# Second attention: where the blocks of weighted sums and the copies of finished sums stand

## The chip, the cores and the metric

One core of a Trainium2 chip runs the whole program. The metric is the device time of one execution in microseconds. The kernel before takes 1193.09 us (median of three runs, 1193.07 to 1196.52).

## The reference, cut to what matters

The program is one transformer layer: modulation, a first attention with 16 heads of 64 over 2 x 1024 tokens, a second attention, and a mixture of eight experts. Only the second attention is touched. Each batch entry is projected to 16 query heads and 4 key and value heads of width 8, rotary factors are applied, and then:

```python
scores = jnp.einsum('bqhd,bkhd->bhqk', q, k) * scale
causal = jnp.tril(jnp.ones((S, S), dtype=bool))
scores = jnp.where(causal[None, None], scores, jnp.finfo(scores.dtype).min)
probs = jax.nn.softmax(scores, axis=-1)
attn = jnp.einsum('bhqk,bkhd->bqhd', probs, v).reshape(B, S, NH * HD)
```

(In the reference `B` is 1 per call; the kernel handles both entries.)

## The kernel before, in words

The program is written by hand, engine by engine. Each engine has its own list of instructions and runs it in that order; engines meet only at counting semaphores. So the order is what the Python loops emit.

The second attention is a loop over eight heads-of-work `J` (two batch entries times four query heads of every key group; all four key groups are computed together), and in each over twelve steps. Steps 0 to 3 belong to the first 512 queries (`c` = 0), steps 4 to 11 to the second 512 (`c` = 1); a step is one tile of 128 keys. At steps 0 to 3 and 8 to 11 the tile crosses the causal diagonal and the widths are 512, 384, 256, 128 columns; steps 4 to 7 are 512 wide.

What a step holds on each engine:

- TensorE (PE): score matmuls of two halves `hh`, four matmuls in all, into two buffers of `SC` (line 1652). They wait for the exponentials of the step before, half by half (line 1646 and those below). Between and behind them stand the pieces of work for the *next* head, which finds the row maxima (lines 1487 and 1490): four pieces at steps 0 and 4 to 8, three at steps 1 and 9, two at steps 2, 3, 10 and 11. A piece goes into one of three banks (`MX` twice, `XP`). Then come the step's side events (`BESIDE`): turning of the next heads' queries (line 1420), turning of finished sums (line 1497), and in some heads one-off work. Pieces and events take the three banks in turn: each must wait until the reader of the use three back is done (`claim`). At the end of every odd step stands a block of weighted sums: `weigh2` (line 1633) for two earlier steps, eight matmuls into `PV`.
- ScalarE (ACT): two exponentials per step (line 735) from `SC` into one of four weight buffers; the copies out of `XP` or `MX` that the side events need (lines 602, 606); and the copy of finished sums `sums2_out` from `PV` to `OE` (line 714), twice per head.
- VectorE (DVE): reduces each piece of maxima (lines 984 and 988), stacks queries for coming heads (lines 971 to 973 and 791), joins the maxima (line 996), and divides the finished sums (lines 1005, 791).
- GpSimd (POOL): sets the masked corner of the diagonal tiles to zero (line 466), two instructions per diagonal step. `weigh2` waits for them.

`weigh2` of steps 0 and 4 waits until the sums before have been copied from `PV`. An exponential waits for `weigh2` of four steps earlier, since that frees its weight buffer. The last head has no pieces of maxima; DVE splits expert weights beside it.

Of the kernel before, what the change touches and what calls it, by code (L numbers as in the profile page):

```python
# [99 lines left out]
def rows(c, kt):  # L100
    off = max(0, kt * 128 - c * CH)
    return off, CH - off
# [51 lines left out]
def build(nc, a_x, Wq, bq, Wk, bk, Wv, bv, Wo, bo, ln1, ln2, wqkv, wo, gate, w13, w2, cin, wmod, rope, out):  # L154
    with ExitStack() as ctx:
# [157 lines left out]
        def weights_of(J, step):  # L313

            return PX0[step] if J == 0 and step in PX0 else PX[step % 4]
# [182 lines left out]
        def _(act):  # L498
# [174 lines left out]
            def beside(kind, n, c):  # L673
                if kind == "qa":
                    q_turned(n, c, bank((kind, n, c)))
                if kind == "qb":
                    q_with_max(n, c, bank((kind, n, c)))
                if kind == "norm3":
                    turned3(n)
                if kind == "kt":  # L680
                    act.wait_ge(s["kz1"], 4)
                    act.wait_ge(s["kT"], 2 * n + c + 1)
                    keys_turned(n, c, bank((kind, n, c)))
                if kind == "aot":
                    act.wait_ge(s["aoT"], 2 * n + c + 1)
                    act.activation(AOT[:, c * CH:(c + 1) * CH], bank((kind, n, c)), ACT.Copy).then_inc(s["aoTc"], 1)
                if kind == "h4":
                    act.wait_ge(s["h4T"], 2 * n + c + 1)
                    act.activation(HH[n][:, c * CH:(c + 1) * CH], bank((kind, n, c)), ACT.Copy, scale=lns[:, 1:2]).then_inc(s["h4Tc"], 1)
# [20 lines left out]
            def sums2_out(J, c):  # L710
                act.wait_ge(s["pv2"], J * PV2 + (4 if c == 0 else 12))
                if J * 2 + c:
                    act.wait_ge(s["ovt"], J * 2 + c)
                act.activation(OV, PV[:, :], ACT.Copy).then_inc(s["ov"], 1)

            for J in range(HEADS):
                for step in range(FSTEPS):
                    c, kt = step // 4 and 1, step if step < 4 else step - 4
                    off, _ = rows(c, kt)
                    if step == 6:  # L720
                        sums2_out(J, 0)
                    for hh in range(2):
                        n = J * ST2 + 2 * step + hh
                        act.wait_ge(s["main2"], n + 1)
                        if J * PV2 + step >= 4:
                            act.wait_ge(s["pv2"], J * PV2 + step - 3)
                        if J == 0 and step < 2:
                            act.wait_ge(s["pv"], UNITS * STEPS - 2 + 2 * step)
                            act.wait_ge(s["sum"], UNITS * ADDS - 2 + 2 * step)
                        if J == 0 and step == 2:  # L730
                            act.wait_ge(s["opb"], 3)
                            act.wait_ge(s["kT"], 2)
                        if J == 0 and step == 6:
                            act.wait_ge(s["opb"], 4)
                        act.activation(weights_of(J, step)[:, 2 * hh:2 * hh + 2, off:CH], SC[:, n % 2, :, off:CH],  # L735
                                       ACT.Exp, scale=HD ** -0.5).then_inc(s["exp2"], 1)
                    for kind, n, c in BESIDE.get((J, step), []):
                        beside(kind, n, c)
                    if (J, step) == (0, 1):
                        inverse(UNITS - 1)  # L740
                    if (J, step) == (0, 4):
                        out_a(3)
                    if J and step == 2:
                        sums2_out(J - 1, 1)
                    if J == 1 and step == 1:
                        inverse_root(9, HALF)
                    if J == 1 and step == 3:
                        norm2(3)
                    if J == 1 and step == 5:
                        squares(3)  # L750
                    if J == 1 and step == 6:
                        inverse_root(10, HALF)
                    if J == 1 and step == 7:
                        norm3(3)
                    if (J, step) in ((6, 8), (6, 11)):
                        squares4(0, step // 11)
                    if J == 7 and step == 1:
                        inverse_root(11, NT)
                    if J == 7 and step in (3, 4):
                        norm4(0, step - 3)  # L760
# [480 lines left out]
        def _(pe):  # L1241
# [395 lines left out]
            for J in range(HEADS):  # L1637
                b = J // HPG
                for step in range(FSTEPS):
                    c, kt = step // 4 and 1, step if step < 4 else step - 4  # L1640
                    off, _ = rows(c, kt)
                    if step in (0, 4):
                        pe.wait_ge(s["qtb"], 2 * J + c + 1)
                    some = maxima_beside(J, step)
                    for hh in range(2):
                        n = J * ST2 + 2 * step + hh
                        if n >= 2:
                            pe.wait_ge(s["exp2"], n - 1)
                        else:
                            pe.wait_ge(s["exp"], UNITS * STEPS)  # L1650
                        for g in (2 * hh, 2 * hh + 1):
                            ins = mm(SC[:, n % 2, g % 2, off:CH], KT[b][g][:, kt * 128:(kt + 1) * 128],  # L1652
                                     QTB[J % 2][:, c * CH + off:(c + 1) * CH], start=True, stop=True)
                        ins.then_inc(s["main2"], 1)
                        half = (len(some) + 1) // 2
                        max_pieces(some[half:] if hh else some[:half])
                    for event in BESIDE.get((J, step), []):
                        claim(event)
                        beside(*event)
                    if (J, step) == (0, 1):  # L1660
                        pe.wait_ge(s["norm"], last)
                        denominators(last)
                    if (J, step) == (0, 4):
                        pe.wait_ge(s["norm"], UNITS)
                        out_part(3, 0)
                    if step % 2:
                        for pvi in (step - 3, step - 2):
                            if pvi >= 0:
                                weigh2(J, pvi)
                            elif J:  # L1670
                                weigh2(J - 1, PV2 + pvi)
# [96 lines left out]
```

## Time and profile before

| what | value |
|---|---|
| median of 3 runs | 1193.09 us |
| profiled execution | 1193.11 us, span 1191.4 us |
| first attention and what precedes it | 0 to 733.8 us of the span |
| second attention | 733.8 to about 1023.8 us |
| experts | from there to the end |
| busy over the span: PE, DVE, ACT, POOL | 96%, 65%, 51%, 52% |
| granted TensorE clock | 0.989 of full speed |

The profiled execution lies 1.7 us above its span; that part lies outside the recorded instructions. Times in rows are microseconds from the span's start.

### The profile page before, as it was taken

What the parts mean: (1) busy time and instruction counts of PE and PEld (TensorE: products, weight loads), DVE (VectorE), ACT (ScalarE), POOL (GpSimd) and SP (SyncE); (2) the same over time, 40 slices, a digit from 0 to 9 for tenths busy, and PEclk for the clock granted to TensorE, in tenths of its full rate; (3) what the DMA queues carried; (4) which work ended last, traced back from release to release, by engine and by line L of the source; (5) the groups of instructions that cost most, each with busy time, mean ns of one, the idle gap of its engine ahead of it and who ended that gap; (6) DMA issues with size and microseconds to landing.
All of it is one profiled execution on the core that took longest, in us unless ns stands there. A gap on an engine that the chain in (4) does not pass through costs nothing.

```text
span 1191.4 us, 18281 instructions
## 1 busy us (share of the span) xinstructions
PE 1146.0 (96%) x6792; PEld 653.3 (55%) x6792; DVE 777.5 (65%) x1392; ACT 603.1 (51%) x874; POOL 624.2 (52%) x458
## 2 busy tenths in 40 slices
PE   5899999999999999999999998999999998999997
PEld 3445444444544445454444444566665664788886
DVE  6766666557666566766567757687877774566655
ACT  2255555444555445555445644476666668443221
POOL 1388887678897778988778864233211112100000
PEclk9699999999999999999999999999999999999999
DMA  6000000000000000000000000000000000000000
GB/s 202 1 1 2 1 1 1 1 1 1 2 1 1 1 1 2 1 1 2 1 1 2 1 1 1 1 1 2 1 1 1 1 2 1 2 1 1 18 1 18
DMA packets 9335, 8.35 MB, mean 7 GB/s; under 512 B 3104, under 2 KB 8736, under 8 KB 8992
## 3 DMA queue, kind: packets, MB, share of 16 engines
q1 hardware_dynamic: 9248, 7.19, 1.9%
q8 instruction: 54, 0.88, 0.3%
q14 instruction: 33, 0.27, 0.1%
HBM read 6.01 MB, written 1.05 MB: 6 GB/s over the span
## 4 chain that ended last, share of the span: by engine, by line
PE 85%; DVE 7%; issue 4%; ACT 3%; POOL 0%; DMA 0%; SPq 0%; DVEq 0%; ACTq 0%
PE SC L1396 19%; PE PV L1407 19%; PE MX L1370 7%; PE PV L1633 6%; PE MX L1707 5%; PE SC L1652 5%; PE MX L1487 4%; PE XP L1353 3%; PE XP L1414 3%; PE XP L1276 2%; PE SC L1695 2%; DVE MC L909 2%; PE SC L1697 2%; PE SC L1696 2%; DVE M L988 2%
## 5 line engine op out<-in xcount | busy, mean ns | idle before, releaser
L455 POOL TENSOR_TENSOR TS<-TS,P 128x1024 f32<-128x1024 f32 x192 | 456.8, 2379 | 90.3 <-ACT P L569 69.9
L909 DVE TENSOR_REDUCE MC<-MX 128x2 f32<-128x1024 f32 x246 | 301.1, 1224 | 159.8 <-PE MX L1370 156.5
L569 ACT ACTIVATE P<-SC 128x1024 f32<-128x1024 f32 x256 | 249.0, 1024 | 211.7 <-PE SC L1396 206.4
L1407 PE MATMUL PV<-P,V 128*64 128x512 f32 x1024 | 247.9, 602 | 0.0
L1396 PE MATMUL SC<-QHL,KK 64*128 64x512 f32 x1024 | 165.0, 400 | 0.0
L1407 PEld LDWEIGHTS PV<-P,V 128*64 128x64 f32 x1024 | 64.2, 136 | 115.5 <-issue 90.4
L1370 PE MATMUL MX<-KK,QHL 64*128 64x512 f32 x492 | 112.9, 454 | 7.3 <-DVE MC L909 6.4
L466 POOL TENSOR_SCALAR_AFFINE_SELECT P<-P 128x256 f32<-128x256 f32 x64 | 26.1, 408 | 178.4 <-ACT P L735 178.3
L735 ACT ACTIVATE P<-SC 128x1024 f32<-128x1024 f32 (+1 forms) x96 | 88.6, 953 | 57.8 <-PE SC L1652 57.6
L1396 PEld LDWEIGHTS SC<-QHL,KK 64*128 64x128 f32 x1024 | 94.1, 186 | 39.5 <-issue 24.0
L452 POOL TENSOR_TENSOR TS<-P 128x1024 f32<-128x1024 f32 x32 | 75.8, 2369 | 70.6 <-ACT P L569 70.6
L988 DVE TENSOR_REDUCE M<-MX 128x1 f32<-128x512 f32 (+2 forms) x128 | 83.7, 683 | 36.9 <-PE MX L1490 18.3
L1370 PEld LDWEIGHTS MX<-KK,QHL 64*128 64x128 f32 x492 | 46.8, 186 | 106.0 <-DVE MC L909 60.6
L1396 PE MATMUL SC<-QHL,KL 64*128 64x512 f32 x512 | 101.2, 391 | 0.0
L1396 PE MATMUL SC<-MWB,OM 64*128 64x512 f32 x512 | 101.0, 390 | 0.0
L771 ACT ACTIVATE P<-SC 128x512 f32<-128x512 f32 x64 | 38.3, 598 | 106.5 <-PE SC L1697 106.3
L791 DVE TENSOR_TENSOR P<-P,SC 128x512 f32<-128x512 f32 x64 | 43.9, 685 | 57.7 <-ACT P L771 57.5
L735 ACT ACTIVATE AT<-SC 128x512 f32<-128x512 f32 (+2 forms) x96 | 61.2, 671 | 24.3 <-PE SC L1652 23.1
L1707 PEld LDWEIGHTS MX<-W2T,P 128*128 128x128 f32 x512 | 60.2, 191 | 12.9 <-DVE P L791 12.2
L1707 PE MATMUL MX<-W2T,P 128*128 128x128 f32 x512 | 64.8, 280 | 2.0 <-DVE P L791 1.4
L577 ACT ACTIVATE QHL<-XP,bqs 128x512 fp32r<-128x512 f32 x31 | 21.4, 689 | 86.6 <-PE XP L1353 86.6
L984 DVE CUSTOM_DVE_ANT_0 TS<-MX,tri 128x384 f32<-128x384 f32 (+1 forms) x74 | 44.5, 617 | 17.3 <-PE MX L1487 16.8
(288 smaller groups left out, 1710.0 us busy)
## 6 DMA issues: line engine op xcount, KB each, us to landing
W13T<-in_L_ffn_w SPq DMA_DIRECT2D x1, 2048.0 KB, 8.0
X<-in_L_attn_x SPq DMA_DIRECT2D x2, 512.0 KB, 5.6
W2T<-in_L_ffn_w SPq DMA_DIRECT2D x1, 1024.0 KB, 9.9
MWB<-MR SPq DMA_DIRECT2D x64, 2.0 KB
out<-AT SPq DMA_DIRECT2D x4, 256.0 KB, 2.3
wqs<-in_L_attn_Wq SPq DMA_DIRECT2D x1, 512.0 KB, 4.2
wos<-in_L_attn_Wo SPq DMA_DIRECT2D x1, 512.0 KB, 5.4
AT<-in_L_wmod SPq DMA_DIRECT2D x1, 384.0 KB, 4.4
```

The source lines that it names most:

```text
L452: pool.tensor_tensor(TS[:, U % 2, :], buf1(0), buf1(1), ALU.add).then_inc(s["sum"], 1)
L455: pool.tensor_tensor(TS[:, U % 2, :], TS[:, U % 2, :], buf1(kt), ALU.add).then_inc(s["sum"], 1)
L569: act.activation(buf1(kt), SCW[:, kt % 2, :], ACT.Exp, scale=DK ** -0.5).then_inc(s["exp"], 1)
L735: act.activation(weights_of(J, step)[:, 2 * hh:2 * hh + 2, off:CH], SC[:, n % 2, :, off:CH], ACT.Exp, scale=HD ** -0.5).then_inc(s["exp2"], 1)
L909: dve.tensor_reduce(MC[:, i % 2, :, i // 2], place(T, i), AX_X, ALU.max).then_inc(s["mred"], 1)
L988: ins = dve.tensor_reduce(M2[:, t, g:g + groups, k], src.rearrange("p (g q) -> p g q", g=groups), AX_X, ALU.max)
L1370: ins = mm(o[:, h, :], QH[T % QBUFS][own, t * 128:(t + 1) * 128], KK[b][own, kc * CH:(kc + 1) * CH], start=True, stop=True)
L1396: ins = mm(SC[:, kt % 2, h, :], k, q[own, :], start=(term == 0), stop=(term == 3))
L1407: ins = mm(PV[64 * h:64 * h + 64, :], V1[b][:, kt, :], buf1(kt)[:, h * CH:(h + 1) * CH], start=(kt == 0), stop=(kt == NT - 1))
L1633: ins = mm(PV[32 * g:32 * g + 32, off:CH], V2[b][:, kt, g, :], weights_of(J, pvi)[:, g, off:CH], start=(kt == 0), stop=(kt == 4 * c + 3))
L1652: ins = mm(SC[:, n % 2, g % 2, off:CH], KT[b][g][:, kt * 128:(kt + 1) * 128], QTB[J % 2][:, c * CH + off:(c + 1) * CH], start=True, stop=True)
L1707: ins = mm(MX[:, c, t * 128:(t + 1) * 128], G[:, c, f, t * 128:(t + 1) * 128], W2T[:, e, f * D:(f + 1) * D], start=(f == 0), stop=(f == 1))
```

## The change

Two things move; nothing is added or removed.

- PE: the block of weighted sums stands at the end of even steps instead of odd ones. At odd step s it held steps s-3 and s-2; at even step s it now holds s-2 and s-1. So the pairs (10, 11 of the head before), (0, 1), (2, 3), (4, 5), (6, 7), (8, 9) stood at steps 1, 3, 5, 7, 9, 11 and now stand at 0, 2, 4, 6, 8, 10. The last pair of the last head follows step 11 in both.
- ACT: the copy of a head's first half of sums stood ahead of the exponentials of step 6 and now stands ahead of those of step 5. The copy of the second half stood behind the exponentials and the side copies of step 2 of the next head, and now stands ahead of the exponentials of step 1.

```diff
-                    if step == 6:
+                    if step == 5:
                         sums2_out(J, 0)
+                    if J and step == 1:
+                        sums2_out(J - 1, 1)
...
-                    if J and step == 2:
-                        sums2_out(J - 1, 1)
...
-                    if step % 2:
-                        for pvi in (step - 3, step - 2):
+                    if step % 2 == 0:
+                        for pvi in (step - 2, step - 1):
                             if pvi >= 0:
                                 weigh2(J, pvi)
                             elif J:
```

The lists of DVE and POOL are the same in both kernels. PE in head 3, steps 2 and 3, before (`SC` are scores, `MX` and `XP` with `QTA` pieces, with `QSJ` a turn of queries, with `OE` the turn of finished sums, `PV` the block):

```order
L1652 MATMUL SC<-QTS,KK 128x256
L1652 MATMUL SC<-QTS,KL 128x256
L1487 MATMUL XP<-KK,QTA 128x512
L1652 MATMUL SC<-QTS,QHL 128x256 x2
L1487 MATMUL MX<-KL,QTA 128x512
L1420 MATMUL MX<-ident,QSJ 128x128 x4
L1652 MATMUL SC<-QTS,KK 128x128
L1652 MATMUL SC<-QTS,KL 128x128
L1487 MATMUL XP<-QHL,QTA 128x512
L1652 MATMUL SC<-QTS,QHL 128x128 x2
L1487 MATMUL MX<-QHL,QTA 128x512
L1497 MATMUL MX<-ident,OE 128x128 x4
```

And the same place after, from the last piece of step 2 on:

```order
L1487 MATMUL MX<-KL,QTA 128x512
L1420 MATMUL MX<-ident,QSJ 128x128 x4
L1633 MATMUL PV<-P,V 32x512 x4
L1633 MATMUL PV<-P,V 32x384 x4
L1652 MATMUL SC<-QTS,KK 128x128
L1652 MATMUL SC<-QTS,KL 128x128
L1487 MATMUL XP<-QHL,QTA 128x512
L1652 MATMUL SC<-QTS,QHL 128x128 x2
L1487 MATMUL MX<-QHL,QTA 128x512
L1497 MATMUL MX<-ident,OE 128x128 x4
```

The block of pair (0, 1) moved from behind the turn of the finished sums to behind the turn of the queries, and nothing stands between the turn of the sums and step 4 now.

PE in head 2, steps 9 and 10, before (`MX<-ident,AT` is the turn of the second batch entry's keys, once in the program):

```order
L1487 MATMUL XP<-QHL,QTA 128x512
L1420 MATMUL MX<-ident,AT 128x128 x4
L1633 MATMUL PV<-AT,V 32x512 x8
L1652 MATMUL SC<-MWB,KK 128x256
L1652 MATMUL SC<-MWB,KL 128x256
L1487 MATMUL MX<-KK,QTA 128x512
L1652 MATMUL SC<-MWB,QHL 128x256 x2
L1487 MATMUL XP<-KL,QTA 128x512
L1420 MATMUL MX<-ident,AT 128x128 x4
```

and after:

```order
L1487 MATMUL XP<-QHL,QTA 128x512
L1420 MATMUL MX<-ident,AT 128x128 x4
L1652 MATMUL SC<-MWB,KK 128x256
L1652 MATMUL SC<-MWB,KL 128x256
L1487 MATMUL MX<-KK,QTA 128x512
L1652 MATMUL SC<-MWB,QHL 128x256 x2
L1487 MATMUL XP<-KL,QTA 128x512
L1420 MATMUL MX<-ident,AT 128x128 x4
L1633 MATMUL PV<-P,V 32x512 x4
L1633 MATMUL PV<-P,V 32x384 x4
```

The block that stood between the two turns of keys is gone from there.

ACT in the same head, before:

```order
L735 ACTIVATE P<-SC 128x1024 x2
L606 ACTIVATE MWB<-MX 128x512
L735 ACTIVATE P<-SC 128x2x384 x2
L735 ACTIVATE AT<-SC 128x2x256 x2
L602 ACTIVATE QTA<-MX 128x512
L714 ACTIVATE OE<-PV 128x512
L735 ACTIVATE AT<-SC 128x2x128 x2
```

and after:

```order
L737 ACTIVATE P<-SC 128x1024 x2
L606 ACTIVATE MWB<-MX 128x512
L714 ACTIVATE OE<-PV 128x512
L737 ACTIVATE P<-SC 128x2x384 x2
L737 ACTIVATE AT<-SC 128x2x256 x2
L602 ACTIVATE QTA<-MX 128x512
L737 ACTIVATE AT<-SC 128x2x128 x2
```

The copy `OE<-PV` moved past the exponentials of steps 1 and 2 and one side copy.

## Rows read from the trace of the kernel before

**Rows 1.** Table of stretches; busy time of each engine, granted clock, DMA.

```profile
core 0: us, PE busy (x) PEld busy (x) DVE busy (x) ACT busy (x) POOL busy (x), PEclk, DMA share, GB/s
...
842.00:878.00 36.00, 35.35 (x236) 22.35 (x235) 28.73 (x75) 24.85 (x35) 6.43 (x16) 1.00 0.00 1
...
988.00:1024.50 36.50, 31.22 (x233) 17.15 (x232) 14.35 (x60) 26.93 (x53) 9.37 (x25) 1.00 0.00 1
sum 290.70, PE 278.16 PEld 169.30 DVE 201.52 ACT 189.61 POOL 65.81; mean PE 34.77 PEld 21.16 DVE 25.19 ACT 23.70 POOL 8.23
```

**Rows 2.** Timeline of PE, heads 2 to 4: start, length, what.

```profile
816.92 0.50 PE L1652 MATMUL SC<-MWB,KK 128*128 128x512 f32 x1
...
852.21 0.50 PE L1652 MATMUL SC<-QTS,KK 128*128 128x512 f32 x1
...
857.77 0.39 PE L1652 MATMUL SC<-QTS,KK 128*128 128x256 f32 x1
...
858.81 0.60 PE L1420 MATMUL MX<-ident,QSJ 128*128 128x128 f32 x4
...
859.91 0.49 PE L1487 MATMUL MX<-QHL,QTA 128*128 128x512 f32 x1
860.68 0.63 PE L1497 MATMUL MX<-ident,OE 128*128 128x128 f32 x4 [0.28 <-ACT OE L714]
861.24 1.71 PE L1633 MATMUL PV<-P,V 128*32 128x512 f32 x16
862.88 0.50 PE L1652 MATMUL SC<-QTS,KK 128*128 128x512 f32 x1
...
873.67 0.49 PE L1487 MATMUL MX<-QHL,QTA 128*128 128x512 f32 x1
874.26 0.44 PE L1487 MATMUL MX<-KK,QTA 128*128 128x384 f32 x1
874.63 1.92 PE L1633 MATMUL PV<-P,V 128*32 128x512 f32 x16
876.49 0.50 PE L1652 MATMUL SC<-QTS,KK 128*128 128x512 f32 x1
...
886.46 0.50 PE L1652 MATMUL SC<-MWB,KK 128*128 128x512 f32 x1
```

**Rows 3.** Timeline of DVE in head 3.

```profile
858.22 0.27 DVE L791 TENSOR_TENSOR QSJ<-qkr,QSJ 128x128 fp32r<-128x128 f32 x1
...
863.89 0.69 DVE L988 TENSOR_REDUCE M<-XP 128x1 f32<-128x512 f32 x1 [1.96 <-PE XP L1487]
864.50 1.28 DVE L988 TENSOR_REDUCE M<-MX 128x1 f32<-128x512 f32 x2
...
872.43 0.22 DVE L971 CAST QSJ<-qkr 128x128 fp32r<-128x128 f32 x1
...
873.53 0.68 DVE L988 TENSOR_REDUCE M<-MX 128x1 f32<-128x512 f32 x1
```

**Rows 4.** Timeline of ACT in head 3.

```profile
856.20 1.53 ACT L735 ACTIVATE P<-SC 128x768 f32<-128x768 f32 x2
...
859.94 0.59 ACT L714 ACTIVATE OE<-PV 128x512 f32<-128x512 f32 x1
```

**Rows 5.** Timeline of POOL in head 3.

```profile
857.79 0.41 POOL L466 TENSOR_SCALAR_AFFINE_SELECT P<-P 128x256 f32<-128x256 f32 x1 [0.31 <-ACT P L735]
```

**Rows 6.** Timeline of DVE in head 2, behind the first turn of keys.

```profile
846.74 1.40 DVE L960 CAST QHL<-MX 32x512 fp32r<-32x512 f32 x2
```

**Rows 7.** Timeline of ACT in the last head.

```profile
1012.49 3.46 ACT L735 ACTIVATE P<-SC 128x1024 f32<-128x1024 f32 x4 [1.35 <-PE SC L1652]
1019.11 2.00 ACT L735 ACTIVATE AT<-SC 128x512 f32<-128x512 f32 x4 [3.16 <-PE SC L1652]
```

**Rows 8.** Timeline of PE at the end of the last head.

```profile
1016.72 1.92 PE L1633 MATMUL PV<-AT,V 128*32 128x512 f32 x16
1018.57 0.39 PE L1652 MATMUL SC<-QTS,KK 128*128 128x256 f32 x1
...
1022.14 0.83 PE L1633 MATMUL PV<-AT,V 128*32 128x256 f32 x16
1023.78 0.63 PE L1497 MATMUL XP<-ident,OE 128*128 128x128 f32 x4 [0.81 <-ACT OE L714]
```

## The prediction, made before the change was run

> **What bounds the kernel now.** I read the table of stretches first. In the second attention PE is busy 278.2 of 290.7 us with a granted clock of 1.00, the other engines far less [rows 1]. So PE sets the pace, and the change can act only through PE's waits, since it neither adds nor removes a matmul. Next I read PE's timeline, and there the starts, not the lengths: recorded lengths overlap, so a wait shows as two starts that lie too far apart. Back to back, a 512-column piece starts 0.23 us behind the last. At step 7 of head 3 two pieces start 0.59 us apart (at 873.67 and 874.26) [rows 2], and DVE's reductions start 0.61 us apart (863.89, 864.50) [rows 3]. That is PE held at DVE's pace by the three banks. The busy column shows nothing of it.
>
> The Trainium skill says the same (page "Perfetto Trace Analysis", section "Identifying the Most-Contended Engine"): matmul busy share is no good measure of headroom. By the busy column, a stretch as long as a steady head has 0.65 us to win [rows 1]. By starts it is about 2.9 us, and the rivals below are priced by starts.
>
> A steady head (3, 4, 5) lasts 886.46 - 852.21 = 34.25 us [rows 2]. Adding every start that comes later than its back-to-back distance, about 2.9 us of it is waiting. The places: 0.54 at step 3, where the turn of finished sums should start at 859.91 + 0.23 = 860.14 and starts at 860.68, since ACT's copy begins only at 859.94 [rows 2, 4]; about 0.8 at step 7; and 0.1 to 0.4 each at the side events of steps 0, 4, 6 and 8, whose bank is still being reduced.
>
> **The change, part by part.** Blocks are as long as before: 1.64 us for pairs (0, 1) and (8, 9) (861.24 to 862.88) [rows 2], 0.79 for (2, 3) and (10, 11), 1.85 for (4, 5) and (6, 7) (874.63 to 876.49) [rows 2]. Entering a block costs 0.09 us beyond a normal start, behind a piece or behind a turn alike; there are as many blocks, so nothing changes.
>
> *The copies.* The wait of 0.54 us at step 3 goes: the copy is made in step 1. It costs ACT 0.49 us ahead of the exponentials of step 1.
>
> *The blocks.* A block is time in which PE asks nothing of DVE or ACT, so they catch up. The question is where they need that. I carried one steady head forward with the rows' spacings (reduction 0.61, or 0.48 for 384 columns; 0.43 from a matmul's start to the start of its reader; 0.13 from the start of DVE's next instruction to PE's claim; exponential pair 1.94, or 1.53 for 384 columns; stacking of queries 0.8 in step 1, 0.61 in step 6). The rules reproduce step 6 to 8 of before: a claim forecast at 873.66 stands at 873.67, one at 874.26 at 874.26 [rows 2, 3]. In each comparison, the blocks done by then are made equal:
>
> - Step 2. Pair (10, 11) now stands ahead of step 1, so step 1's pieces come 0.7 us later, and DVE stacks the queries right behind them. In before the stacking ended at 858.49 and the turn started at 858.81, free [rows 2, 3]. Now it ends at 7.13 us into the head; the turn starts at 7.20 where PE could be there at 6.9. Ahead of it, the second half of step 2's scores waits 0.3 for exponentials that follow the copy [rows 4]. Start of step 3: 0.65 us late.
> - Steps 3 and 4. The 0.54 is won. But pair (0, 1) no longer stands between steps 3 and 4, where DVE had 1.96 us of idle time [rows 3]. DVE comes to step 4's pieces behind its join and division, and the last piece and turn of step 4 wait 0.4 us each. Start of step 5: 0.5 late.
> - Steps 5 and 6. Without pair (2, 3) between them, waits of 0.3 and 0.35 (before 0.1 and 0.1). Then pair (4, 5) covers stacking and division, which run from 872.43 to 873.53 in before [rows 3], and step 7 runs without its 0.8 us of waits. Start of step 8: level with before.
> - Step 8. No block ahead of it: its side turn waits for DVE, in all 0.8 us against 0.25. Start of step 9: 0.5 late.
> - Steps 9 to 11. Step 10's second half waits 0.3 for step 9's exponentials, against 0.15 to 0.3 of waits at steps 10 and 11 before. End: 34.67 against 34.25, so **+0.42 us a steady head**, three heads: +1.3.
>
> *POOL.* Blocks now need the corner of the step just in front. That is one select of 0.41 us behind an exponential [rows 5]. PE reaches the block of step 2 about 0.9 us after the select is done. At step 10 the margin is 0.1 us or less: costed at 0, and at the select's own 0.45 if the cover is gone.
>
> *Head 2.* It holds the two turns of keys. DVE takes 1.40 us for each from the bank [rows 6], and the second turn claims the first one's bank. In before pair (6, 7), 1.85 us, stood between them and hid it. Now PE waits about 1.3 us at step 10. DVE's stacking of keys (0.9 us) falls into step 6 without the block that stood behind step 5, about 0.6 more. With the 0.4 of a steady head: **+2.3**. Bounds: +0.4 if DVE happens to be early, +3.
>
> *Heads 0, 1 and 6.* They have turns at odd steps that ask DVE for nothing or little. The same walk gives +0.1, -0.1 and -0.15: **0**, bounds -1.5 and +1.5 together.
>
> *The last head.* No pieces, so ACT's chain of exponentials leads, and it has two gaps in which it waits for PE: 1.35 us at step 8 and 3.16 us at step 10 [rows 7]. The second comes from pair (6, 7) standing between step 9 and step 10 (1016.72 to 1018.57) [rows 8]. It now stands behind step 8, where PE waits for exponentials anyway. Step 10's scores come about 1.6 us earlier; pair (8, 9) moves ahead of step 11, so the last pair has to wait for exponential and select (about 0.4 + 0.45) but its 1.64 us no longer lies in front of it. The ACT gap at step 7 grows by about 1.0 and the one at step 8 shrinks by as much. I get the last block's end (1022.97 before [rows 8]) **1.6 us earlier**; bounds 0 and 2.5.
>
> **Sum.** 1.3 + 2.3 + 0 - 1.6 = about +1.9 us on the profiled execution's 1193.11 us (0.02 above the median): **1195.0 us**, +0.16%.
>
> **The rivals.**
>
> *The blocks fill the holes and nothing comes back* (faster). The 0.54 at step 3 and 0.8 at step 7 go in heads 1 to 6, 1.6 in the last: 6 x 1.34 + 1.6 = 9.6, 1183.5 us. For it: those two waits are the largest. Against it: DVE is busy 28.7 of 36 us [rows 1] and has its idle time exactly behind today's blocks [rows 3], so the holes move along. Half of it would give 1188.5. Chance of any result below 1189.5: 0.12.
>
> *Exponential and select end after PE is there* (slower). The blocks now hang on the step just in front; at steps 2 and 10 my margins are small. If PE gets there first, it pays up to the select's 0.45 us at each of two blocks in seven heads, 6.3 us, and exponentials behind it are no later, so nothing gives it back: 1201 us. It decides once the select's end lies more than 0.1 us behind the last piece of the step. For it: the 0.1 at step 10. Against it: turns of 0.4 us stand ahead of the block at all other steps. Together with waits in heads 0, 1 and 6 that I set at 0, the chance of a result above 1196.7 is 0.22, more likely near 1198 than 1201.
>
> *It does nothing that counts*: head 2 costs less and the steady waits trade evenly, 1193 us less some of the last head's gain, 1191.5 to 1193. This lies within what I call no change.
>
> **How the numbers follow.** Forecast, 1193 to 1196.7: 0.45. Even trade, 1189.5 to 1193: 0.21. Faster rival: 0.12. Slower rival: 0.22. About 0.3%, 3.6 us, is what a measurement of this kernel can tell from no change: faster 0.12, same 0.66, slower 0.22. The range for 8 in 10 leaves out a tenth on either side: 1189.5 to 1199.
>
> **What would show it.** In a steady head: the turn of queries at step 2 starts 7.2 us in; no wait of PE for the copy of sums at step 3; pieces of step 7 start 0.23 us apart; the start of step 8 stays near 24.3 us in; the head lasts 34.7. In head 2 the second turn of keys waits for DVE and the head lasts about 37.6 against 35.3. In the last head the ACT gap before step 10 shrinks from 3.16 to about 1 us. Wrong, if steady heads come out shorter than 34.2, if blocks wait for POOL, or if the last head is no shorter.

## The result and the profile after

The changed kernel takes 1203.46 us (median of five runs, 1203.24 to 1204.26). The kernel before, run beside it, takes 1196.15 us (five runs, 1193.07 to 1198.83). The ratio is 1.0066 with a 95% interval of 1.0046 to 1.0086: slower. The forecast was 1195.0 us, the range 1189.5 to 1199.0; both are missed.

The runs of before spread more than the difference that the forecast spoke of: of thirteen beside the first experiments, three lay at 1192.8 to 1194.0 (mean granted clock 0.988 or 0.989), eight at 1196.2 to 1196.5 and two above 1198.5 (0.985 to 0.987). Its profiled execution, 1193.11 us, is one of the short ones. So I compare traces stretch by stretch and use the medians only for verdicts. One run of the kernel e8 below, 2181.88 us, was in a slow state and counts in its recorded median of 1191.50; its other five have a median of 1191.04.

The profiled execution of after: 1203.82 us, span 1202.1 (before 1193.11 and 1191.4). The cause of the 10.7 us is read in two views. The first is the table of stretches for the second attention, one steady head, and the last head in pieces, which answers to [rows 1]:

```profile
core 0: us, PE busy (x) PEld busy (x) DVE busy (x) ACT busy (x) POOL busy (x), PEclk, DMA share, GB/s
734.80:1034.60 299.80, 283.25 (x1805) 169.18 (x1804) 201.88 (x560) 192.27 (x297) 66.13 (x156) 0.99 0.00 1
892.07:927.50 35.43, 34.27 (x223) 20.68 (x223) 25.38 (x69) 22.52 (x31) 6.54 (x17) 1.00 0.01 1
1000.11:1006.20 6.09, 4.57 (x33) 2.64 (x32) 3.37 (x9) 6.06 (x18) 2.60 (x7) 1.00 0.00 0
1006.20:1009.40 3.20, 3.20 (x19) 0.60 (x17) 0.00 (x0) 0.88 (x2) 1.64 (x7) 0.50 0.02 5
1009.40:1015.00 5.60, 4.96 (x40) 3.17 (x36) 1.58 (x4) 5.02 (x13) 0.77 (x2) 0.98 0.00 0
1015.00:1019.80 4.80, 3.57 (x12) 1.89 (x16) 2.02 (x5) 4.50 (x6) 0.00 (x0) 0.65 0.00 0
1019.80:1034.50 14.70, 12.88 (x104) 6.73 (x96) 5.29 (x37) 8.42 (x14) 3.29 (x8) 1.00 0.01 2
```

A steady head is 35.43 us long. In the last head the granted clock, the column behind POOL, is 0.50 for a stretch and 0.65 on average over another. Before, it was 1.00 there throughout [rows 1]. The second view is PE's timeline at head 3, which answers to [rows 2]:

```profile
856.65 0.46 PE L1652 MATMUL SC<-QTS,KK 128*128 128x512 f32 x1
...
864.34 0.63 PE L1420 MATMUL MX<-ident,QSJ 128*128 128x128 f32 x4 [0.61 <-DVE QSJ L791]
864.89 1.71 PE L1633 MATMUL PV<-P,V 128*32 128x512 f32 x16
...
867.56 0.60 PE L1497 MATMUL MX<-ident,OE 128*128 128x128 f32 x4
...
880.16 0.40 PE L1487 MATMUL MX<-KL,QTA 128*128 128x512 f32 x1
880.39 0.40 PE L1487 MATMUL XP<-QHL,QTA 128*128 128x512 f32 x1
...
892.07 0.46 PE L1652 MATMUL SC<-MWB,KK 128*128 128x512 f32 x1
```

The turn of finished sums (867.56) follows the piece ahead of it at once, and step 7's pieces start 0.23 us apart: both waits that the change was to meet are gone. In their place PE waits 0.61 us at step 2 for DVE to stack the queries, and the head is longer. From the starts of the scores in both traces:

| stretch | before | after | difference | forecast |
|---|---|---|---|---|
| up to head 0 | 733.85 | 734.76 | +0.9 | 0 |
| heads 0 and 1 | 83.07 | 83.47 | +0.4 | about 0 |
| head 2 | 35.29 | 38.42 | +3.1 | +2.3 |
| heads 3 to 5 | 102.70 | 106.28 | +3.6 | +1.3 |
| head 6 | 36.47 | 37.17 | +0.7 | about 0 |
| last head, to the turn of its sums | 32.40 | 34.44 | +2.0 | -1.6 |
| experts, to the end | 167.6 | 167.5 | 0 | 0 |

The first row lies in code that did not change. In other kernels with the same code there it is anything from 733.57 to 735.94, so it is scatter. Three misses remain to be explained: 0.8 us a head in heads 2 to 5, 1.1 us in heads 0, 1 and 6, which I set to zero, and 3.6 us in the last head.

### The profile page after: what moved, and what is told of

Its sections match the earlier page's. It is cut to its first block, busy times and chain, and to the rows that moved or that the text cites. A ratio compares the mean times of both kernels' runs of the same rounds, so it can differ in the third digit from the quotient of the medians.

```text
span 1202.1 us, 18281 instructions
## 1 busy us (share of the span) xinstructions
PE 1152.4 (96%) x6792; PEld 653.8 (54%) x6792; DVE 778.0 (65%) x1392; ACT 606.4 (50%) x874; POOL 624.7 (52%) x458
## 3 DMA queue, kind: packets, MB, share of 16 engines
HBM read 6.01 MB, written 1.05 MB: 6 GB/s over the span
## 4 chain that ended last, share of the span: by engine, by line
PE 85%; DVE 8%; issue 4%; ACT 2%; DMA 0%; SPq 0%; POOL 0%; DVEq 0%; ACTq 0%
PE SC L1396 19%; PE PV L1407 19%; PE MX L1370 7%; PE PV L1633 6%; PE MX L1707 5%; PE SC L1652 4%; PE MX L1487 3%; PE XP L1353 3%; PE XP L1414 3%; PE XP L1276 2%; PE SC L1695 2%; PE SC L1697 2%; DVE MC L909 2%; PE SC L1696 2%; DVE M L988 2%
## 5 line engine op out<-in xcount | busy, mean ns | idle before, releaser
L1396 PEld LDWEIGHTS SC<-QHL,KL 64*128 64x128 f32 x512 | 48.7, 186 | 11.1
```

The lines of the kernel that those rows point to most:

```text
L1396: ins = mm(SC[:, kt % 2, h, :], k, q[own, :], start=(term == 0), stop=(term == 3))
```

## The experiments

Of each kernel, the median and its ratio to the kernel before in the same group; then from its profiled execution the length of head 3 and of the last head (to the turn of its sums), and the number of stretches at a granted clock of 0.50 in the last head.

| kernel | median us | ratio, 95% | head 3 | last head | at 0.50 |
|---|---|---|---|---|---|
| before | | 1 | 34.25 | 32.40 | none |
| after | 1203.46 | 1.0066 [1.0046, 1.0086] | 35.42 | 34.44 | 2 |
| e1 blocks alone | 1217.95 | 1.0182 [1.0159, 1.0206] | 36.75 | 34.30 | 1 |
| e2 copies alone | 1220.82 | 1.0208 [1.0191, 1.0225] | 37.12 | 39.71 | 3, one twice as long |
| e3 last head old | 1202.98 | 1.0059 [1.0043, 1.0076] | 35.40 | 34.62 | 1 |
| e4 only last head new | 1194.58 | 0.9984 [0.9975, 0.9994] | 34.24 | 32.32 | 1 |
| e5 waits filled | 1201.15 | 1.0045 [1.0029, 1.0061] | 35.43 | 31.62 | none |
| e6 queries first | 1197.07 | 1.0018 [0.9992, 1.0044] | 34.60 | 31.59 | none |
| e7 keys apart | 1202.56 | 1.0051 [1.0035, 1.0067] | 36.40 | 34.55 | 2 |
| e8 copy ahead | 1191.50 | 0.9961 [0.9947, 0.9974] | 33.76 | 35.38 | 2 |
| e9 with fillers | 1189.74 | 0.9956 [0.9941, 0.9972] | 33.78 | 31.05 | none |
| e10 pair early | 1191.87 | 0.9977 [0.9965, 0.9989] | 33.43 | 34.33 | 1 |
| e11 narrow selects | 1199.16 | 1.0036 [1.0022, 1.0051] | 34.97 | 33.25 | 1 |
| e12 without fillers | 1190.81 | 0.9962 [0.9950, 0.9975] | 33.77 | 31.05 | none |
| e13 all together | 1187.73 | 0.9925 [0.9904, 0.9946] | 33.42 | 31.04 | none |
| e14 first wait filled | 1202.93 | 1.0051 [1.0035, 1.0067] | 35.39 | 31.59 | none |
| e15 other wait filled | 1202.40 | 1.0046 [1.0024, 1.0068] | 35.42 | 33.20 | 1 |

### The two halves of the change, each alone

e1 moves the blocks and leaves the copies; e2 moves the copies and leaves the blocks.

```diff
 (e1, on before)
-                    if step % 2:
-                        for pvi in (step - 3, step - 2):
+                    if step % 2 == 0:
+                        for pvi in (step - 2, step - 1):
 (e2, on before)
-                    if step == 6:
+                    if step == 5:
                         sums2_out(J, 0)
+                    if J and step == 1:
+                        sums2_out(J - 1, 1)
...
-                    if J and step == 2:
-                        sums2_out(J - 1, 1)
```

> Only the blocks move behind even steps; ACT's copies of finished sums stay where they were (step 6, and behind the exponentials of step 2). Theory 'blocks': the 10 us come from the blocks' places (steady heads at 35.4 us against 34.25, head 2 at 38.4, last head at 34.4). Then this kernel has the loss of the changed kernel and, on top of it, the wait of 0.54 us at step 3 for the copy, as far as DVE is not late there anyway: 1203 to 1207 us, steady heads 35.4 to 35.9. Rival 'copies': the copy of 0.49 us ahead of the exponentials of step 1 is what makes everything late; then this kernel is at 1197 to 1199 us and a steady head at 34.5 to 34.8.

> Only the copies move (to step 5, and ahead of the exponentials of step 1); the blocks stay behind odd steps. ACT then waits in steps 1 and 5 for a block that PE reaches only behind the scores of that step. Theory 'blocks': little happens, since ACT is busy 0.5 to 0.6 of a head and catches up: the 0.54 us at step 3 go, and something comes back at steps 2 and 6: 1191 to 1199 us. Rival 'copies': slower by most of the 10 us, 1200 us or more.

Measured: 1217.95 and 1220.82 us, each over twice as far from before as the whole change. e1 alone is far above its 1207; for e2, "little happens" falls. e1, PE and then ACT, at step 2 of head 3:

```profile
869.22 0.63 PE L1420 MATMUL MX<-ident,QSJ 128*128 128x128 f32 x4 [0.61 <-DVE QSJ L791]
871.11 1.71 PE L1633 MATMUL PV<-P,V 128*32 128x512 f32 x16 [1.27 <-ACT OE L714]
```

```profile
869.88 0.60 ACT L602 ACTIVATE QTA<-MX 128x512 fp32r<-128x512 f32 x1 [0.87 <-PE MX L1420]
870.38 0.59 ACT L714 ACTIVATE OE<-PV 128x512 f32<-128x512 f32 x1
```

The block of step 2 opens a new sum in `PV` and must wait until ACT has copied the old one. The old place of the copy is behind the side copy `QTA<-MX`, which itself waits for PE's turn (869.22). So PE waits 1.27 us for a chain that it started itself. e2, ACT and then PE, is the mirror image:

```profile
866.70 0.60 ACT L714 ACTIVATE OE<-PV 128x512 f32<-128x512 f32 x1 [1.61 <-PE PV L1633]
```

```profile
865.78 0.86 PE L1633 MATMUL PV<-AT,V 128*32 128x256 f32 x16
868.05 0.39 PE L1652 MATMUL SC<-QTS,KK 128*128 128x256 f32 x1 [1.42 <-ACT P L737]
```

ACT stands 1.61 us at the copy, since the block it copies is behind step 1's scores on PE; the exponentials queued behind it are late, and PE's next scores wait 1.42 us. Part of both losses is the clock: from head 0 on, the profiled execution of e1 has five stretches at 0.50, that of e2 has four, one of them twice as long. Head 4 of e1, with one, is 1.62 us longer than head 3, so five come to an estimated 8 us of the 25.6 and 27.6 by which these two executions lie above before. The rest is still over twice the whole change's. So neither half is to blame for the 10 us: each alone costs more, and the two belong together. The prediction's step that costs the pair as a whole stands.

### The last head, in the old and the new order

e3 takes the change for heads 0 to 6 and the old order for head 7; e4 the reverse.

```diff
+                    fresh = J < HEADS - 1        # e4: J == HEADS - 1
-                    if step % 2:
-                        for pvi in (step - 3, step - 2):
+                    if step % 2 == (0 if fresh else 1):
+                        for pvi in ((step - 2, step - 1) if fresh else (step - 3, step - 2)):
```

(The copies follow in the same way.)

> The change in heads 0 to 6, head 7 as in the kernel before. Theory 'the last head lost 2.0 us to a halved clock': with the old order of head 7 TensorE stays at a granted clock of 1.00 there, the head takes 32.4 us again, and the total is 2.0 us below the changed kernel, 1201.5 us. Rival 'the clock falls in the last head for what comes before it, not for its order': the head has a stretch at 0.50 here too, and the total stays at 1203 to 1204 us or above.

> Heads 0 to 6 as in the kernel before, head 7 in the changed order. Theory 'the order of the last head makes PE wait long enough for the clock to fall': two stretches at a granted clock of 0.50, the last head takes 34.4 us, and the total is 2.0 us above the kernel before, about 1195 us against its 1193.1. Rival 'the order is better by itself and the clock fell by accident': granted clock 1.00 throughout, the last head 1.6 us shorter than 32.4, total 1191.5 us.

e3: 1202.98 us, but not for the reason given. Its last head is 34.62 us long and has a stretch at 0.50, in step 9, behind waits of PE of 0.64 and 0.31 us and the router's sixteen matmuls of 16 columns. Before has the same step with waits of 0.65 and 0.30 us, and its clock stayed at 1.00. So the old order is no protection, and the first theory falls. e4 fits neither expectation: 1194.58 us, 0.9984 [0.9975, 0.9994] of before, and a last head of 32.32 with one stretch at 0.50, not two and not none. That the new order is better by itself, and the half clock takes it back, is shown below by e12, whose last head takes 31.05 us at full clock.

### The waits and the clock

PE's timeline of after, at the two places where the clock falls:

```profile
1005.12 0.39 PE L1652 MATMUL SC<-QTS,KK 128*128 128x256 f32 x1 [1.05 <-ACT P L737]
...
1006.25 3.21 PE L1633 MATMUL PV<-P,V 128*32 128x512 f32 x16
...
1016.23 0.61 PE L1652 MATMUL SC<-QTS,KK 128*128 128x512 f32 x1 [1.39 <-ACT P L737]
```

The block at 1006.25 takes 3.21 us where the same sixteen matmuls take 1.71 at full clock (864.89, above). At a granted clock of 0.50 TensorE runs at 1.2 GHz instead of 2.4. Ahead of each stretch PE had waited over a microsecond for exponentials. e5 puts matmuls that nobody reads into these two waits:

```diff
+for at, n in ((1, 4), (5, 6)):
+    BESIDE.setdefault((HEADS - 1, at), []).append(("fill", n, at))
...
+                if kind == "fill":
+                    for i in range(n):
+                        mm(o, KT[1][0][:, 0:128], QTB[1][:, 0:CH], start=True, stop=True)
```

> The changed kernel with work that nobody reads in the two longest waits of PE in the last head: four matmuls of 512 columns into a free bank behind step 1, six behind step 5 (PE waited 1.05 and 1.39 us there, one matmul takes some 0.22). Theory 'the waits bring the clock down': without them the granted clock stays at 1.00 through the last head, which takes 32.4 - 2.1 + 0.2 = 30.5 us to the turn of sums instead of 34.44, and the total is 3.5 to 4 us below the changed kernel, 1199.6 us. Rival 'the clock falls there whatever PE does': two stretches at 0.50 again, the total at 1203.5 to 1205.

> The changed kernel with four matmuls that nobody reads in the wait of 1.05 us behind step 1 of the last head alone. Theory 'each fall of the clock follows its own wait': the first stretch at 0.50 goes, the second, behind the wait of 1.39 us at step 6, stays: the profiled run 1.5 to 2 us below the changed kernel, 1201.5 to 1202. Rival 'the clock falls by chance of where a wait lands, and any shift of the work can bring or take a stretch': no stretch or two, the total at 1199.8 or at 1203.5.

> The changed kernel with six matmuls that nobody reads in the wait of 1.39 us behind step 5 of the last head alone. Theory 'each fall of the clock follows its own wait': the first stretch at 0.50 (behind the wait at step 2) stays, the second goes: 1201.5 to 1202 us. Rival 'by chance of where a wait lands': no stretch or two, 1199.8 or 1203.5.

e5: the last head is 31.62 us long at a granted clock of 1.00, 2.8 less than in after; all four runs have a mean clock of 0.988 or 0.989, where four of the five of after have 0.985. The total, 1201.15, is 2.3 us below after, less than the 3.5 to 4 expected. e15, with the first wait left, keeps the first stretch and loses the second:

```profile
998.80:1004.00 5.20, 3.88 (x30) 2.25 (x30) 3.42 (x9) 5.20 (x15) 2.00 (x6) 1.00 0.00 0
1004.00:1008.00 4.00, 3.80 (x20) 1.24 (x20) 0.00 (x0) 1.89 (x5) 2.28 (x8) 0.57 0.02 4
1008.00:1030.00 22.00, 20.93 (x150) 11.90 (x146) 7.56 (x40) 17.09 (x30) 3.39 (x9) 1.00 0.00 1
```

That is the theory's picture. But e14, with the other wait left, has no stretch at all in its profiled execution. Its timeline of PE and the table of the same stretch:

```profile
1015.75 0.50 PE L1658 MATMUL SC<-QTS,KK 128*128 128x512 f32 x1 [1.39 <-ACT P L740]
```

```profile
1017.00:1034.00 17.00, 15.13 (x117) 8.47 (x116) 7.77 (x43) 11.63 (x17) 3.27 (x8) 1.00 0.01 1
```

The wait of 1.39 us is there to the hundredth, and the clock stays. e14's nine runs fall into two kinds: four at 1201.7 to 1202.1 us with a mean clock of 0.989, five at 1202.9 to 1204.3 with 0.985 to 0.987. So the clock never fell in the last head of the three profiled executions in which both waits were filled (e5, e9, e13), but a wait that is left does not always bring it down (e6 and e12 below have both waits and no fall), and e3 shows a fall behind shorter ones. The rival, chance, holds for half of it. The Trainium skill (page "TensorE: Matmul & The Clock Gate", section "Part 1: The HAM clock gate") says that the chip judges activity in a beat of its own that doesn't start with the kernel; the same wait with and without a fall agrees with that. No run here was made to test it.

Nor is it shown that the new order brings more falls than the old one. Without fillers, the last head in the new order was profiled in six kernels (after, e4, e6, e7, e11, e12) and shows 2, 1, 0, 2, 1 and 0 stretches at 0.50; in the old order, or with only e8's copy and e10's pair moved, in four (before, e3, e8, e10), with 0, 1, 2 and 1. Both come to one for each execution. That before's profiled execution had none was its luck.

### DVE behind POOL

DVE's timeline of after at head 3, and POOL's beside it:

```profile
863.03 0.46 DVE L971 CAST QSJ<-qkr 128x128 fp32r<-128x128 f32 x1
863.52 0.46 DVE L972 CAST QSJ<-qkr 128x128 fp32r<-128x128 f32 x1
863.93 0.27 DVE L791 TENSOR_TENSOR QSJ<-qkr,QSJ 128x128 fp32r<-128x128 f32 x1
```

```profile
863.00 0.41 POOL L466 TENSOR_SCALAR_AFFINE_SELECT P<-P 128x256 f32<-128x256 f32 x1 [0.29 <-ACT P L737]
863.50 0.41 POOL L466 TENSOR_SCALAR_AFFINE_SELECT AT<-AT 128x256 f32<-128x256 f32 x1
```

Each cast lies beside a select and takes 0.46 us. The same two in the kernel before, where the select started at 857.79 [rows 5], between the starts of the casts:

```profile
857.67 0.22 DVE L971 CAST QSJ<-qkr 128x128 fp32r<-128x128 f32 x1
857.93 0.35 DVE L972 CAST QSJ<-qkr 128x128 fp32r<-128x128 f32 x1
```

The cast that was already running took 0.22 us. The one that started beside the running select ended 0.08 us behind the select's end (858.28 and 858.20), and so do both casts above (863.49 and 863.41, 863.98 and 863.91). Stacking takes 1.17 us (863.03 to 864.20) where I reckoned 0.8. e11 narrows these two selects and nothing else, which leaves a part of the mask out; e6 moves the stacking ahead of the step's reductions.

```diff
 (e11, on after)
+                            wide = 8 if (pvi, hh) in ((1, 1), (2, 0)) else 128
-                            blk = weights_of(J, pvi)[:, 2 * hh:2 * hh + 2, off:off + 128]
+                            blk = weights_of(J, pvi)[:, 2 * hh:2 * hh + 2, off:off + wide]
 (e6, on after)
+                    if (J, step) in STACK and step == 1:
+                        stack_q(*STACK[J, step])
                     reduce_pieces(maxima_beside(J, step))
...
-                    if (J, step) in STACK:
+                    if (J, step) in STACK and step != 1:
                         stack_q(*STACK[J, step])
```

> The changed kernel with two of POOL's selects in each head, the second half of step 1 and the first of step 2, narrowed from 128 to 8 columns (part of the mask is left out). In the changed kernel DVE's two casts of stacking stand exactly beside these selects and take 0.46 us each; in the kernel before 0.22 and 0.35 with one select beside them. Theory 'SBUF-to-SBUF work of DVE is slowed while POOL's select runs': both casts take 0.22 us, the turn of step 2 starts 0.4 to 0.5 us earlier, a steady head is at 34.9 to 35.0 instead of 35.43, the total at 1200.5 to 1201. Rival 'the casts are slow for another reason, a bank or PE's weight loads': the casts stay at 0.46 and the steady heads at 35.4.

> The changed kernel, but DVE stacks the queries of step 1 ahead of that step's reductions, where PE runs the block of weighted sums. Theory 'DVE is late at step 2 and that lateness stays': the wait of 0.61 us ahead of the turn of step 2 goes, step 2 starts as before, a steady head takes 34.8 to 35.0 instead of 35.43, six heads that have this stacking give 2.5 to 3.5 us: 1200 to 1201 us. Rival 'DVE makes it up by step 8 anyway': steady heads within 0.1 us of 35.4, total 1203.

e11, DVE, and PE's turn behind it:

```profile
863.30 0.26 DVE L972 CAST QSJ<-qkr 128x128 fp32r<-128x128 f32 x1
863.60 0.23 DVE L973 CAST QSJ<-qkr 128x128 fp32r<-128x128 f32 x1
```

```profile
864.18 0.63 PE L1421 MATMUL MX<-ident,QSJ 128*128 128x128 f32 x4 [0.18 <-DVE QSJ L792]
```

The casts fall to 0.26 and 0.23, the turn starts 864.18 - 856.90 = 7.28 us into the head (after: 7.69; forecast 7.20), and a steady head takes 34.97. The theory held in the casts, the turn and the head; the median, 1199.16 us, lies below its 1200.5 to 1201. So it is shown that POOL's select lengthens a DVE cast between SBUF tiles. It is no factor of two: a cast that starts beside a select ends 0.08 us behind the select's end, here too (select 863.27 to 863.48, cast to 863.56) and in every other profiled execution, unless its own 0.22 us last longer, as in e6. The cost is what is left of the select. The Trainium skill (page "GPSIMD Engine Reference", section "Specifications") says that GpSimd shares its SBUF interfaces with VectorE, with contention for DVE instructions in a two-port mode or with two SBUF inputs. The longer casts agree with that, but no run here shows in which mode they ran.

In e6 the casts lie in DVE's idle time beside the block of pair (10, 11) and take the short form:

```profile
858.41 0.22 DVE L971 CAST QSJ<-qkr 128x128 fp32r<-128x128 f32 x1
858.67 0.23 DVE L972 CAST QSJ<-qkr 128x128 fp32r<-128x128 f32 x1
```

```profile
854.73 0.45 PE L1654 MATMUL SC<-QTS,KK 128*128 128x512 f32 x1
...
861.65 0.60 PE L1422 MATMUL MX<-ident,QSJ 128*128 128x128 f32 x4
...
889.33 0.46 PE L1654 MATMUL SC<-MWB,KK 128*128 128x512 f32 x1
```

The turn of step 2 waits for nothing, 6.92 us in, and each of heads 1 to 6 is 0.5 to 0.8 us shorter than in after. Head 3 takes 34.60, below what I expected, and the gain of step 2 is kept to the head's end. Rival "DVE makes it up" falls: lateness from step 2 was carried whole through the head. The median falls by 6.4 us to 1197.07. In the profiled execution heads 1 to 6 give 4.6 us and the last head 2.9: it has no stretch at 0.50, with the same order and the same waits as in after.

### Head 2

e7 puts the second turn of keys one step later.

```diff
-          (2, 9): [("kt", 1, 0)], (2, 10): [("kt", 1, 1)],
+          (2, 9): [("kt", 1, 0)], (2, 11): [("kt", 1, 1)],
```

> The changed kernel with the second turn of keys one step later (head 2, step 11 instead of 10), so that a score step lies between the two. Theory 'the second turn waits for DVE to empty the first one's bank, because no block stands between them any more': step 10 of head 2 falls from 4.46 to about 3.2 us and a part comes back at step 11: head 2 at 37.4 instead of 38.42, total 1202.4. Rival 'DVE is behind there whatever the order, with 2.8 us for the two turns': head 2 stays at 38.2 to 38.5.

Head 2 falls to 37.17 us, as step 10 no longer waits (2.85 us long against 4.46). But head 3 grows to 36.40, from 35.42. PE at head 3's first step:

```profile
854.60 0.48 PE L1652 MATMUL SC<-QTS,KK 128*128 128x512 f32 x1
...
857.10 0.47 PE L1487 MATMUL XP<-QHL,QTA 128*128 128x256 f32 x2 [0.30 <-DVE QHL L960]
...
858.33 0.66 PE L1420 MATMUL MX<-ident,QSJ 128*128 128x128 f32 x4 [0.15 <-DVE M L988]
...
859.70 0.44 PE L1652 MATMUL SC<-QTS,KK 128*128 128x384 f32 x1
```

Step 0 takes 5.10 us instead of 4.12. Both heads together win 0.27 us of the 1.25. DVE's 2.8 us for the keys have to find a hole, and there is none behind step 11 either. The wait was placed rightly; that it could be moved away was not.

### What is to be won from the kernel before

The prediction found 0.54 us at step 3 and 0.8 at step 7. e8 goes for the first alone, e10 for both; e12 adds the new order of the last head to e8, e9 adds the fillers too, and e13 is e9 with the pair of e10.

```diff
 (e8, on before)
                     if step == 6:
                         sums2_out(J, 0)
+                    if J and step == 2:
+                        sums2_out(J - 1, 1)
...
-                    if J and step == 2:
-                        sums2_out(J - 1, 1)
 (e10, on e8)
-                    if step % 2:
-                        for pvi in (step - 3, step - 2):
+                    if step % 2 and step != 7 or step == 6:
+                        for pvi in (step - 3, step - 2) if step != 6 else (4, 5):
```

> The kernel before, where only ACT's copy of the last head's finished sums moves ahead of the exponentials of step 2; the blocks stay. It stands where the block of pair (10, 11) is done before step 2's scores, so ACT waits for nothing. Theory 'the wait of 0.54 us at step 3 is real and can be had alone': step 2 to 3 is 0.5 us shorter in heads 1 to 7, of which DVE takes back a part: a steady head 33.8 to 34.2 instead of 34.25, total 0 to 3 us below the kernel before. Rival 'exponentials of step 2 come 0.5 us later and PE pays for that at step 3': steady heads at 34.2 to 34.5, total no better than before.

> The copy alone moved ahead of step 2's exponentials, as in the kernel of 1191.5 us, and pair (4, 5) one step earlier, behind step 6 instead of step 7, the other pairs as before. Theory 'a block only helps the pieces that come right behind it': the waits of about 0.8 us in step 7 go, but step 8's side turn and step 9's pieces have no block ahead of them and wait 0.5 to 0.8 us more: a steady head at 33.5 to 34.0 against 33.76, the total within 1.5 us of 1191.5. Rival 'step 7's waits are free to win': steady heads at 33.0, seven heads give 5 us, 1186.5 us.

> A candidate to beat both kernels: heads 0 to 6 as in the kernel with the copy alone moved ahead of step 2's exponentials (1191.5 us), head 7 in the changed order, with the ten matmuls that nobody reads in PE's two longest waits of that head. Theory 'gains add up, and the filled waits keep the clock': 1191.5 minus 2.1 for the last head's order: 1189.4 us, granted clock 1.00 through the last head, and little scatter. Rival 'the fillers delay the scores by as much as the clock gives': 1190.5 to 1192.

> The same as the candidate with fillers, without the fillers. Theory 'the waits bring the clock down, but not in each run': runs without a stretch at 0.50 in the last head at 1189.2 us, runs with one 2 us above, with two 4 us above; the median 1190 to 1193. Rival 'the clock has nothing to do with the fillers': the same median as with the fillers, within 0.5 us.

> A candidate: heads 0 to 6 with the copy ahead of step 2's exponentials and pair (4, 5) behind step 6, head 7 in the changed order with the ten matmuls that nobody reads. Theory 'the gains add up': the pair's place gave 0.34 us a steady head (33.43 against 33.77), 0.2 to 0.4 in heads 0 to 6, 2.1 in all; from 1189.74 that leads to 1187.6 us, with a granted clock of 1.00 in the second attention. Rival 'the pair's place only moved work into the last head': 1189 to 1190.

e8, ACT and then PE at step 3 of head 3:

```profile
858.26 0.60 ACT L714 ACTIVATE OE<-PV 128x512 f32<-128x512 f32 x1 [0.17 <-PE PV L1633]
```

```profile
860.26 0.50 PE L1487 MATMUL MX<-QHL,QTA 128*128 128x512 f32 x1
860.60 0.60 PE L1497 MATMUL MX<-ident,OE 128*128 128x128 f32 x4
```

The turn starts 0.34 us behind the piece instead of 0.77 [rows 2]; the head is at 33.76 against 34.25, and DVE takes nothing back. 1191.50 us: moving this one call beats the kernel before by 0.4%.

e10, PE at step 7:

```profile
873.95 0.40 PE L1487 MATMUL MX<-QHL,QTA 128*128 128x512 f32 x1
874.20 0.44 PE L1487 MATMUL MX<-KK,QTA 128*128 128x384 f32 x1
...
876.35 0.49 PE L1487 MATMUL XP<-KK,QTA 128*128 128x512 f32 x1
876.83 0.66 PE L1420 MATMUL MX<-ident,QSJ 128*128 128x128 f32 x4
```

The pieces of step 7 start 0.25 us apart instead of 0.59 [rows 2], and at step 8 the turn comes 0.48 behind its piece. Head 3 takes 33.43: 0.33 of 0.8 us is kept. That is the theory of the holes that move along, here with its size. The total, 1191.87, shows none of it; in the profiled execution the last head, whose order is the old one but for the copy and the pair, is 1.9 us longer than before's, 1.6 of it in step 9, where the granted clock fell to 0.50 (6.63 us against 5.00).

e9 and e12 have the same head lengths to 0.03 us and the same last head, 31.05, without a stretch at 0.50 in either profiled execution. Their runs are 1189.49 to 1190.96 with the fillers and 1189.39 to 1192.39 without. The fillers cost nothing in length. That they keep off the slower runs, two of nine above 1192 without them, and are worth 1.07 us in the median rests on these 15 runs alone and is not shown. e13 reaches 1187.73 us, 0.9925 [0.9904, 0.9946] of the kernel before, as the gains added up to. It is the best version.

## Why the prediction was wrong, by its own steps

**Right:** that in heads 0 to 6 PE's waits are all the change acts on, with the granted clock at 1.00 there in both traces; that the 0.54 at step 3 and the waits of step 7 are real and go (867.56, 880.16 to 880.39); that the holes move along; that no block in a steady head waits for POOL; that head 2 pays most, at its second turn of keys:

```profile
853.43 0.63 PE L1420 MATMUL MX<-ident,AT 128*128 128x128 f32 x4 [0.98 <-ACT KL L597]
```

```profile
851.93 1.40 DVE L960 CAST QHL<-MX 32x512 fp32r<-32x512 f32 x2
```

It starts 1.46 us behind the piece ahead of it (851.97), 0.23 would be back to back, and 1.3 us of waiting was forecast. The row names ACT's copy, but that ended at 852.70; DVE's casts from the same bank ended at 853.33, 0.10 us ahead of the turn. The gap of ACT ahead of step 10 of the last head fell from 3.16 us [rows 7] to 0.86.

**Mis-sized: "DVE stacks the queries right behind them", at 0.8 us.** It took 1.17 us. I had 0.22 and 0.35 for the casts in the trace of before, and the 0.35 stood beside a select there too, which I passed over. Against my walk, with the blocks done by then made equal, head 3 of after is late by 1.29 us at the start of step 3 (0.65 forecast), 1.08 at step 5 (0.5), 0.69 at step 8 (0), 1.16 at step 9 (0.5) and 1.17 at the end (0.42). So the miss of 0.6 to 0.75 us is there by step 3 and is carried through the head. In the new order casts and exponentials of step 1 both come 0.8 to 0.9 us later in the head, and both selects fall exactly on the casts (863.00 and 863.03, 863.50 and 863.52). With the selects narrowed heads 1 to 6 lose 0.21 to 0.46 us each, 2.5 in all. The steady head is then at 34.97 against 34.67 forecast. Of the 0.3 us left, 0.2 is there by step 3 (0.88 us late against 0.65); no run shows what makes it. So **"+0.42 us a steady head"** should have been +1.2, **"Head 2, +2.3"** misses by the same 0.8, and **"Heads 0, 1 and 6: 0"** by 1.1. (The terms of the sum as written add up to 2.0 us, not 1.9; that changes nothing here.)

**Failed: the last head, "1.6 us earlier".** As a walk over waits it was right in sign: with no stretch at 0.50, the new order takes 31.6 us behind changed heads (e5, e6, e14), 0.8 less than before, and 31.05 behind those of e8 (e9, e12), 1.35 less, where 1.6 was forecast. What it left out was the clock: it took each matmul at full speed, though its own walk let PE wait for exponentials there. In before the longest such wait of the last head is 0.65 us, in after 1.39. Two stretches cost 34.44 - 31.6 = 2.8 us; one costs 1.3 (e4 against e12) to 1.6 (e15 against e14). That cost is shown, but not that the change brings it: the old order shows as many stretches a profiled execution, and the forecast started from an execution that had none.

**The rivals.** The slower rival had the direction right, with 0.22 for all above 1196.7, but its price ended at 1201, and its mechanism is not what happened. Of all blocks of the second attention only the last waits for a select:

```profile
1033.33 0.42 PE L1633 MATMUL PV<-AT,V 128*32 128x128 f32 x8 [0.69 <-POOL AT L466]
```

POOL's part in the result is another: not that PE waits for its selects, but that DVE's casts end later beside them.

**What stays open.** Where before's longer runs lose their 3 us: only the short kind was profiled. Their mean clock of 0.985 to 0.987, as in after's runs, points to stretches at 0.50, and e8 and e2 show one in head 0 as well; this is argued, not shown. Open is also what decides whether the clock falls at a wait of 0.6 to 1.4 us.

## What to carry to other kernels

A wait seen in a trace is a price only at its place: a block that covers one hole uncovers another, and of 0.8 us here 0.33 could be kept. Before moving work, list what will run beside each SBUF-to-SBUF instruction of DVE in its new place, and look for a row in which its time is already longer. Where a stretch of PE is thinned out to waits near a microsecond, price it with the clock at half speed too, and ask whether the profiled execution that the sum starts from was one that was spared. Try the smallest part of a change alone: here one moved call, e8, gained 0.4% where the whole change lost 0.7%.

## What the runs showed of the hardware

- A DVE cast of 128x128 from SBUF to SBUF took 0.22 us alone, 0.46 when it started with a POOL select of 128x256 (0.41 us), 0.35 when it started 0.14 us into one, and 0.23 to 0.26 beside selects of 128x16; one that ran already when the select started took 0.22. The longer ones ended 0.08 us behind the select's end, in all profiled executions. Reductions from `MX` and `XP` started 0.61 us apart beside selects as well.
- The granted clock went to 0.50 for some three us at a time (1006.20 to 1009.40) behind waits of PE of 1.05 and 1.39 us, in e3 behind 0.64 and 0.31 and sixteen narrow matmuls; the same waits at the same places left it at 1.00 in other runs (e6, e12, and before for those of e3). One such stretch cost 1.3 to 1.6 us, where two kernels with the same order and nearly the same heads in front could be compared.
- Ten matmuls of 512 columns in waits of 1.05 and 1.39 us cost nothing: the last head is 31.62 us with them (e5) and 31.59 without (e6), 31.05 with (e9) and without (e12).
